# Raw weight slots and the places of the operand parts in the expert stage of a three-layer kernel

## The diff under test

The rule for the raw slots is cast by the kind of product, no longer by the chunk's number: the second load of a q6 chunk may take slots 6 to 12 from q6's first chunk (62) on, before from chunk 68 on, and the first loads of chunks 62 to 67 may take slot 5 as well. Parts and expert steps move: s1a0 and s1a1 from chunks 59 and 60 to 33 and 35; s1l0 and s1l1 from 92 and 94 to 80 and 84; n3h0, n3h1, n2a0, n2a1, n2h0, n2h1 and the eight n3l one to four chunks earlier; a2l0 and a2l1 later by one and two; l2, l3 and l4 later by one; u, ka, kb and kc earlier by one.

```diff
@@ slots_for(n, j)
     kind = kind_of(n)
     if n < N_FFN:
         return [n % 4]
-    if N_FFN + 52 <= n < N_FFN + 68:
+    if kind == "p7" and n >= N_FFN + 52:
         return [5, 6, 7] if j else [0, 1, 2, 3, 4]
-    if j and n >= N_FFN + 68:
+    if j and kind != "p7":
         return range(6, 13) if kind == "q6" else range(8, 13)
     return [*range(6), *range(8, 13)] if kind == "q3" else range(6)
@@ the places
-PARTS_AT = {24: ["n3a0"], 25: ["n3b0"], 27: ["n3a1"], 28: ["n3b1"], 30: ["n3h0"], 31: ["n2a0"], 33: ["n2a1", "n3h1"], 36: ["n2h0"],
-            38: ["n2h1"],
+PARTS_AT = {24: ["n3a0"], 25: ["n3b0"], 27: ["n3a1"], 28: ["n3b1", "n3h0"], 30: ["n2a0"], 31: ["n2a1", "n3h1"], 33: ["s1a0", "n2h0"],
+            34: ["n2h1"], 35: ["s1a1"],
             45: ["q3a0"], 47: ["q3b0"], 49: ["q3h0"], 50: ["q3a1"], 52: ["q3b1"], 54: ["q3h1"], 55: ["n2l0"], 57: ["n2l1"],
-            59: ["s1a0"], 60: ["s1a1"], 62: ["a2h0"], 63: ["a2h1"], 66: ["a2l0"], 69: ["a2l1"],
-            78: ["s1h0"], 79: ["s1h1"], 92: ["s1l0"], 94: ["s1l1"]}
+            62: ["a2h0"], 63: ["a2h1"], 67: ["a2l0"], 71: ["a2l1"], 78: ["s1h0"], 79: ["s1h1"], 80: ["s1l0"], 84: ["s1l1"]}
 for _t in range(8):
-    PARTS_AT.setdefault(35 + _t, []).append(f"n3l{_t}")
+    PARTS_AT.setdefault(34 + _t, []).append(f"n3l{_t}")
     PARTS_AT.setdefault(55 + 3 * _t, []).append(f"q3l{_t}")
-EXPERTS_AT = {47: ["l0"], 48: ["l1"], 73: ["l2"], 74: ["l3"], 76: ["l4"], 79: ["u"], 80: ["ka"], 81: ["kb"], 83: ["kc"], 84: ["x"],
+EXPERTS_AT = {47: ["l0"], 48: ["l1"], 74: ["l2"], 75: ["l3"], 77: ["l4"], 78: ["u"], 79: ["ka"], 80: ["kb"], 82: ["kc"], 84: ["x"],
               86: ["w"], 87: ["w1"], 89: ["r"], 90: ["r1"]}
```

## The computation

```python
x = x + xattn(_layernorm(x), ctx_4096, ...)
x = x + attn(_layernorm(x), wq, wk, wv, wo)
x = x + ffn(_layernorm(x), gate_w, base_w, base_b, lora_A, lora_B)

def ffn(x, ...):                                # D_IN = D_OUT = 2048, E, K, R = 8, 2, 16
    gate_logits = jnp.einsum('bsd,ed->bse', x, gate_w)
    weights, selected = jax.lax.top_k(gate_logits, K)
    weights = jax.nn.softmax(weights.astype(jnp.float32), axis=2).astype(x.dtype)
    result = jnp.einsum('bsd,od->bso', x, base_w) + base_b
    w_full = jnp.sum(jax.nn.one_hot(selected, E, dtype=x.dtype) * weights[..., None], axis=2)
    low = jnp.einsum('bsd,erd->ebsr', x, lora_A)
    lora_out = jnp.einsum('ebsr,eor,bse->bso', low, lora_B, w_full)
    return result + SCALING * lora_out
```

## The kernel as it stood

| | |
|---|---|
| time, median of 3 runs | 2160.54 us (2159.67 to 2161.09) |
| the profiled execution, its own time | 2161.09 us |
| its span in the trace | 2159.3 us |
| PE busy | 1861.6 us, 86% |
| DVE busy | 1448.1 us, 67% |
| POOL busy | 1137.1 us, 53% |
| ACT busy | 1129.2 us, 52% |

### One profiled run, no edit

The page is one execution under the profiler, slowest core; times in us unless marked ns, Lnnn a source line. Parts: engine busy times, 40 slices in busy tenths (PEclk is TensorE's granted clock), DMA queues, the critical chain, the costliest instruction groups (busy, mean ns, idle before and its releaser), DMA issues. The chain is left out here.

```text
span 2159.3 us, 37970 instructions
## 1 busy us (share of the span) xinstructions
PE 1861.6 (86%) x14129; PEld 1501.3 (70%) x14129; DVE 1448.1 (67%) x2226; ACT 1129.2 (52%) x2523; POOL 1137.1 (53%) x942
## 2 busy tenths in 40 slices
PE   4678789777752648999999999999999999999899
PEld 3566567666540246788878888888878887788787
DVE  5999999999999988834444611144448635786763
ACT  7999999999946664423332422233323324323222
POOL 2333444434427504766654556556655547977554
PEclk9999999999985869999999999999999999999999
DMA  9999999999922025522235443222244435586485
GB/s 387 399 379 386 374 348 360 340 339 352 354 75 91 20 61 170 169 93 80 85 116 185 146 141 107 90 88 80 88 168 147 139 108 199 164 270 223 152 293 170
DMA packets 169912, 428.56 MB, mean 198 GB/s; under 512 B 16896, under 2 KB 45824, under 8 KB 168064
## 3 DMA queue, kind: packets, MB, share of 16 engines
q1 hardware_dynamic: 161376, 409.81, 54.6%
q10 hardware_dynamic: 8064, 14.68, 1.8%
q0 software_dynamic: 288, 1.64, 0.2%
HBM read 392.51 MB, written 33.55 MB: 197 GB/s over the span
## 5 line engine op out<-in xcount | busy, mean ns | idle before, releaser
L1594 POOL TENSOR_TENSOR t<-t,t 128x512 fp32r<-128x512 f32 (+1 forms) x472 | 679.5, 1454 | 568.8 <-ACT t L1583 496.7
L2421 PE MATMUL ps<-t,t 128*128 128x512 f32 x1792 | 712.6, 398 | 20.0 <-POOL t L1594 13.4
L2423 PE MATMUL ps<-t,t 128*128 128x512 f32 x1792 | 700.7, 391 | 0.0
L2422 PE MATMUL ps<-t,t 128*128 128x512 f32 x1792 | 699.9, 391 | 0.0
L1583 ACT ACTIVATE t<-t 128x512 fp32r<-128x512 f32 (+1 forms) x472 | 282.7, 608 | 640.3 <-PE ps L2423 365.4
L904 PE MATMUL ps<-t,t 128*128 128x128 bf16 (+1 forms) x5889 | 404.0, 223 | 168.3 <-DVE t L587 157.0
L904 PEld LDWEIGHTS ps<-t,t 128*128 128x128 bf16 x5889 | 345.4, 100 | 246.6 <-DVE t L587 217.9
L587 DVE TENSOR_SCALAR t<-t,t 128x1601 bf16<-128x1601 f32 x453 | 465.7, 1054 | 5.1 <-PE ps L904 0.5
L816 ACT ACTIVATE t<-t,t 128x1601 int8<-128x1601 f32 x256 | 418.9, 1636 | 8.1 <-DVE t L746 8.0
L2421 PEld LDWEIGHTS ps<-t,t 128*128 128x128 f32 x1792 | 337.4, 188 | 100.8 <-POOL t L1594 21.0
L2423 PEld LDWEIGHTS ps<-t,t 128*128 128x128 f32 x1792 | 337.1, 188 | 71.7
(11 more groups left out here) (278 smaller groups left out, 1978.1 us busy)
## 6 DMA issues: line engine op xcount, KB each, us to landing
t<-ctxT SPq DMA_DIRECT2D x256, 800.5 KB, 6.8
t<-wqkv SPq DMA_DIRECT2D x192, 256.0 KB, 3.1
t<-wb SPq DMA_DIRECT2D x144, 256.0 KB, 4.1
t<-wo SPq DMA_DIRECT2D x128, 256.0 KB, 4.6
t<-xT SPq DMA_DIRECT2D x48, 256.0 KB, 7.2
t<-x1d SPq DMA_DIRECT2D x32, 256.0 KB, 4.9
x2d<-t SPq DMA_DIRECT2D x32, 256.0 KB, 2.0
t<-x2d SPq DMA_DIRECT2D x8, 1024.0 KB, 8.6
```

The costliest lines, as they stand in the source:

```text
L1594: e.tensor_tensor(wlo[r][:, 0:nk, :], raw[RAW_OF[n, 0]][:, 0:nk, :], wh[r][:, 0:nk, :].bitcast(F32), ALU.subtract).then_inc(w_lo, 1)
L2421: e.matmul(bank[:, :], wh[r][:, q, :], xl, start=(begins and q == 0), stop=False)
L2422: e.matmul(bank[:, :], wlo[r][:, q, :], xh, start=False, stop=False)
L2423: m = e.matmul(bank[:, :], wh[r][:, q, :], xh, start=False, stop=(ends and q == nk - 1))
```

## Timing with the edit

New time over old: 1.0052, so slower.

The changed kernel takes 2169.71 us (median of 4 runs, 2169.3 to 2173.93), against 2160.11 us before: a ratio of 1.0052, 95% interval 1.0036 to 1.0068, so 9.6 us slower. Two more executions, the profiled one (2172.13 us) and one of 2173.57 us, are not in that median; over all six it is 2171.06 us, and the ratio of 1.0052 fits these six (1.0051) and not the four (1.0044). The profiled one has a span of 2170.3 us, 11.0 us over the span before.

What follows compares the result with a forecast made beforehand. The prediction took TensorE as the bound in the last stage, with only its few gaps to be won. It summed 10.7 + 1 - 5 = 6.7 us slower, about 2167 us, between 2160 and 2174.

Steps and rivals of the forecast that it cites:

- direction: Whole kernel: slower, with a chance of 0.68, against 0.25 for the same and 0.07 for faster.
- main cause: At q6's start: the second load of its first chunk takes slot 8 and waits for p7's end; 10.7 us lost.
- that stall: At q6's start: TensorE sits through issue, landing, sum, rounding and remainder, about 8 us; 10.7 us with clock and catching up.
- catching up: At q6's start, after the wait: 1 us more, with GpSimd full.
- The clock term: At q6's start: 1.7 us added to the wait of about 8 us for the clock.
- The turn of the expert weights: In q3, the gap at 2010 us: 6.7 us more VectorE work against a start about one chunk earlier; 1 us lost.
- The start of p7: At p7's start: nothing lost, as two s1a subtractions join a full VectorE while the n3 parts go one chunk sooner.
- The gain ahead of the last block: At the gap at 2040 us: moving s1's second halves away wins 3.6 us of wait and 1.7 us of clock, 5 in all.

## Review

### Why the prediction was right in its direction and main cause, and wrong in four of its sizes

The costs below are read off one profiled execution of each kernel: how much longer TensorE took from one fixed point of its work to the next than in the kernel before. p7 and q6 are the third and the fourth of the seven block products.

**The main cause, as forecast.** The loss comes mostly from one load. Under the new slot rule the second load of q6's first chunk goes to slot 8, which lies over an operand that p7 still reads; SyncE therefore waits until p7's last matmul, and everything for q6 waits behind SyncE. In the changed kernel the load began at 1946.78 us, when TensorE ended p7, and TensorE waited 5.6 us for it; the part from inside p7 to q6's end took 7.6 us longer. With only the slot rule put back the kernel took 2164.36 us, not 2169.71 us, and had no wait there; with the slot rule as the only change it took 2168.49 us against 2160.02 us. By the medians the rule thus costs 5.4 us on top of the moves, and 8.5 us alone. With slot 8 opened one chunk later the wait was 2.9 us, two chunks later none.

**The size of that stall was put too high.** The prediction counted 8 us of wait, 1.7 us of lower clock and 1 us of catching up, 10.7 us; measured, the part lost 7.6 us. The preparation was quicker than in the rows it was taken from: the load landed in 2.68 us, not 3.9 to 5.1, as SyncE had stood for 14 us and the DMA engines were busy for 0.20 of the stretch; the remainder took 1.27 us, not 1.72. And there was no catching up: no other chunk of q6 was waited for. The row to take was one of an empty queue; the rows used came from a crowded one (the DMA share was 0.57 and 0.86 in the two stretches of 10 us from 2040 us on).

**The clock term held.** Behind the 5.6 us wait the granted clock was 0.71 over 1950 to 1960 us. The eight matmuls from 1952.30 to 1955.84 us took 3.5 us where eight at the full clock's spacing of 0.23 us take 1.8, so 1.7 us were lost. The Trainium skill, TensorE: Matmul & The Clock Gate, Part 1, says that after idleness the gate passes half the clock, 1.2 GHz in place of 2.4; the spacing of 0.43 against 0.23 us agrees.

**The turn of the expert weights was put too low: 1 us, and it was 4.1.** This is the place in q3 where TensorE waits for VectorE's expert steps; the change puts the second halves of the difference s1, two subtractions, among these steps. The prediction set 6.7 us of such work against a start about one chunk earlier. A chunk is 2.7 us (12 matmuls, 0.23 us apart), so its own numbers leave 4.0 us and not 1; no reason was given for the rest. Before the change VectorE was busy without a break from the first of these steps behind the logits to the turn (1996.71 to 2012.24 us), so added work had no gap to go into. In the changed kernel the two took 4.6 us, and TensorE's wait grew from 2.5 to 6.2 us. In the kernel with the old slot rule, putting these two operations back alone took 5.6 us of work away, brought the turn 4.5 us earlier, and left a wait of 1.6 us in place of 6.1. The long wait also brought another dip of the clock, to 0.70 from 2020 to 2030 us in the changed kernel; before it was 0.83 at its place.

**The start of p7 was put at nothing, and it cost 3.5 us.** The cause is the other half of the difference s1, the two subtractions s1a. Before, VectorE was full up to about 1872 us and then had room; with them it was full for some 8 us more. From 1870 to 1880 us, before and after:

```profile
1870.00:1880.00 10.00, 9.72 (x44) 7.71 (x43) 4.94 (x5) 6.46 (x7) 10.00 (x9) 1.00 0.65 200
...
1870.00:1880.00 10.00, 8.65 (x37) 6.46 (x35) 9.93 (x6) 3.42 (x6) 10.00 (x6) 1.00 0.72 220
```

The two subtractions (3.4 us each there) made the sums of p2 later, and with them their stores, behind which SyncE gives out the next weights. One of these stores in SyncE's queue before, then after, then with the two subtractions alone put back (slot rule of before):

```profile
1872.40 0.34 SPq L2148 DMA_DIRECT2D out<-t  x1
...
1875.12 0.34 SPq L2147 DMA_DIRECT2D out<-t  x1
...
1874.46 0.43 SPq L2147 DMA_DIRECT2D out<-t  x1
```

Counted from p2's first block it stands at 29.4 us before, at 32.7 us after, and at 30.1 us with the two put back. (The store ahead of it, 1867.40 us before and 1869.68 after, is as late with the two put back; ahead of it an n2 subtraction stands earlier in the order.) With them put back the loss at p7's start fell from 3.5 to 0.2 us, so it is s1a's almost whole, and the time from 2164.36 to 2161.79 us; part came back ahead of q6, where they then stood (2.2 us). The prediction let two subtractions join a full VectorE and set the n3 parts' earlier start against them: that start gave nothing back.

**The gain ahead of the last block was 3.7 us, not 5.** (The 5 stood for 3.6 us of wait and 1.7 us of lower clock.) It came from moving the second halves of s1 away, as forecast: with them put back it was gone. The dip of the clock went (0.83 before, 1.00 after), the wait shrank from about 4.0 to 1.9 us but stayed. The two operations of 6.69 us had stood at the head of a chain that also held residual loads, which SyncE gives out only once VectorE has used the last ones, and the weights behind them. That part is still there, before and after:

```profile
2041.14 0.96 DVE t L2339
...
2042.11 0.33 SPq L2172
...
2051.17 0.75 DVE t L2338
2051.93 0.94 SPq L2171
```

**The sum.** 10.7 + 1 + 0 - 5 gave 6.7 us; the profiled executions give 7.55 + 4.14 + 3.50 - 3.67, less the 0.51 us that the later execution was ahead at p2, 11.01 us, and the medians 9.6 us. The stall was put 3.1 us too high; the turn and the start of p7 were put 3.1 and 3.5 us too low, and the gain 1.3 us too high. That the errors cancelled in part and the total came out near is luck; the direction and the main cause are not.

### What to carry to other kernels

When a rule deals out buffers by "least recently used", a buffer that has never been used comes first, and its first use may carry a wait that no later use has: list which load gets it, and count how many chunks of work the matmul engine still has when that wait ends. The chain from issue to operand, less that work, is the stall (5.6, 2.9 and 0 us for zero, one and two chunks here). And before work is moved, look at the receiving stretch: on an engine that is full and that someone waits for, most of what was put there came out as delay (5.6 us of work moved the turn of the expert weights by 4.5 us, and the clock dipped behind the longer wait), and moving these two subtractions cost about 6 us there, more than the 3.8 us won where they were taken away.

### What the runs showed of the hardware

A 256 KB load that found the DMA engines idle landed in 2.68 us; 5.07 and 5.14 us were seen for the same size in stretches of 10 us with a DMA share of 0.87 and 0.86. GpSimd's 128x512 subtraction took 1.27 us in the stretch where VectorE waited, and two that ran beside a full VectorE took 2.1 us each (4.22 us for both, in the first row below, from GpSimd's timeline after):

```profile
1854.15 4.22 POOL L1593 TENSOR_TENSOR t<-t,t 128x512 fp32r<-128x512 f32 x2
...
1950.98 1.26 POOL L1593 TENSOR_TENSOR t<-t,t 128x512 fp32r<-128x512 f32 x1 [7.53 <-ACT t L1582]
```

The Trainium skill, SBUF — State Buffer, section SBUF: two separate sides, has VectorE operations with two inputs in SBUF and GpSimd operations that read SBUF take turns on a shared port pair, held for a whole instruction; the longer times agree with that, and no run here separates it from other causes.
